# First layer: the three expert tiles of a step as one group, one operation per engine

### What is the reference?

```python
xn = _layernorm(x)
# half 1, _L0_attn_ref: recurrence over the tokens of a batch
k, v, r = projections of mixes of xn and xn shifted by a token     # r = sigmoid(...)
wkv = scan: exp weights, running maximum pp, running sums aa, bb
s = einsum('bth,oh->bto', r * wkv, W_o)
# half 2, _L0_ffn_ref: xn2 = rms_norm(xn) * scale
ids = argmin(_dist2(xn2, centroids))
for e in range(8):
    h = einsum('bsd,dh->bsh', xn2, up_w[e])        # 128 -> 512
    a, g = split(h, 2)
    y = einsum('bsh,hd->bsd', a * silu(g), down_w[e])   # 256 -> 128
    out = where(ids == e, y, out)
x = x + s * silu(out + xn)
# second layer: block attention and a routed attention, not touched
```

### Which lines change?

The three tiles of a step become one group. The up-products of the three tiles go to three neighbouring PSUM banks (one set, where there were two single banks in turn), the transposes of the three to one bank, the down-products of the three to another. The tanh, the two VectorE operations, the copy after the transposes, the copy of the result, the skip addition, the load of the tokens and the store are one instruction each for all three tiles; only the scaling by row factors and the loads of the up weights stay single. Gate, hidden and scaled-token buffers are single, the transposed tokens and the results double. A group's stages are a step apart: scaling, transposes and copy in its first step, up-products, tanh and VectorE operations in the next, down-products, copy and skip addition in the one after, the store in the fourth. On ScalarE the exponentials of the recurrence now come first in a step. The gathering of the first rows for the second layer starts one step later (22 for 21).

```diff
...
@@ -180,15 +180,13 @@
         NQ = 4
         TPS = 3
         NUP = 4
-        G = NQ * TPS
+        NG = NST // TPS
+        NXS = 4
         FIRST = 11
-        END = FIRST + NST // TPS
-        OFF = TPS * (NQ - FIRST % NQ) % G
-        H0 = -(-FIRST // NQ)
-        LAST = 6
+        END = FIRST + NG
         EARLY = FIRST - 4
         LAGD = 1
-        TAKE = 21
+        TAKE = 22
         OPEN = NT // NCH + NE
         assert NST * NCH * NE == 9 * HID and NST % TPS == 0 and END + 3 >= B + 6
 
@@ -245,10 +243,10 @@
         done = sb("chunks_done", [P, NST])
         tile_expert = sb("tile_expert", [P, NST], i32)
 
-        xs_t = [sb(f"xs_t{i}", [P, ROW]) for i in range(G)]
-        xsT = three("xsT", [P, P])
-        gate, hid, xsr = ([work[:, (3 * k + i) * HID:(3 * k + i + 1) * HID] for i in range(3)] for k in range(3))
-        ys_t = three("ys_t", [P, D])
+        xs_t = [sb(f"xs_t{i}", [P, TPS, ROW]) for i in range(NXS)]
+        xsT = two("xsT", [P, TPS, P])
+        gate, hid, xsr = (work[:, 3 * k * HID:3 * (k + 1) * HID].rearrange("p (i c) -> p i c", i=TPS) for k in range(3))
+        ys_t = two("ys_t", [P, TPS, D])
 
         v_ = [sb(f"values{i}", [P, SEQ]) for i in range(NQ)]
         rtanh = two("rtanh", [P, SEQ])
...
@@ -319,7 +317,9 @@
         s_rwkv = sem("rwkv_ready")
         s_so = sem("s_in_psum")
         s_s = sem("s_kept")
-        psU, psX, psY, psO = PS[0:2], PS[2:4], PS[4], PS[5]
+        psU = psU_banks.rearrange("p (i x c) -> p i x c", i=TPS, x=2)
+        psX, psY = (PS[k][:, 0:TPS * P].rearrange("p (i c) -> p i c", i=TPS) for k in (3, 4))
+        psO = PS[5]
         psK, psR, psV = PS[6][:, 0:SEQ], PS[7][:, 0:SEQ], PS[7][:, SEQ:]
         psT, psD, psP = PS[0:2], PS[2:4], PS[4]
 
@@ -331,16 +331,9 @@
         def runs(t):
             return not isinstance(t, int) or 0 <= t < B
 
-        def tile(quad, p, turn, k):
-
-            place = TPS * p + turn - k + OFF
-            h, q = quad - H0 + place // G, place % G
-            t = G * h + q
-            return None if isinstance(t, int) and not 0 <= t < NST else (t, h, q)
-
-        def arrivals(h, q):
-
-            return 16 * (G // 3 * h + q // 3 + 1)
+        def group(s, k):
+
+            return s - FIRST - k if 0 <= s - FIRST - k < NG else None
 
         def run(eng, step, first=0):
 
@@ -397,31 +390,31 @@
             sp.dma_start(down[:, :], down_w).then_inc(s_we, 16)
             sp.wait_ge(s_scat, 16 * NT)
 
-            def load(t, h, q):
-                after(sp, s_xsr, t - 2)
+            def load(g):
+                after(sp, s_xsr, g - 1)
                 apart(sp)
-                after(sp, s_skip, t - G + 1)
+                after(sp, s_skip, g - NXS + 1)
                 apart(sp)
-                sp.dma_start(xs_t[q][:, :], xs_dram[bass.ds(t * P, P), :]).then_inc(s_xs[q % 3], 16)
-
-            def store(t, h, q):
-                sp.wait_ge(s_skip, t + 1)
+                sp.dma_start(xs_t[g % NXS][:, :, :], xs_dram[bass.ds(g * TPS * P, TPS * P), :].rearrange("(i p) c -> p i c", p=P))\
+                  .then_inc(s_xs[g % 2], 16)
+
+            def store(g):
+                sp.wait_ge(s_skip, g + 1)
                 apart(sp)
-                sp.dma_start(ys_dram[bass.ds(t * P, P), :], ys_t[q % 3][:, :]).then_inc(s_ys[q % 3], 16)
+                sp.dma_start(ys_dram[bass.ds(g * TPS * P, TPS * P), :].rearrange("(i p) c -> p i c", p=P),
+                             ys_t[g % 2][:, :, :]).then_inc(s_ys[g % 2], 16)
 
             expert_registers = [sp.alloc_register(f"up_expert{i}") for i in range(TPS)]
 
-            def load_up(t, h, q):
+            def load_up(t):
                 after(sp, s_up, t - NUP + 1)
-                sp.load(expert_registers[q % TPS], tile_expert[0:1, bass.ds(t, 1)])
-                e = sp.snap(expert_registers[q % TPS], min_val=0, max_val=NE - 1)
+                sp.load(expert_registers[t % TPS], tile_expert[0:1, bass.ds(t, 1)])
+                e = sp.snap(expert_registers[t % TPS], min_val=0, max_val=NE - 1)
                 apart(sp)
-                sp.dma_start(up[q % NUP][:, :], up_w[:, bass.ds(e * 2 * HID, 2 * HID)]).then_inc(s_upl[q % NUP], 16)
-
-            for t in range(3):
-                load(t, 0, t)
+                sp.dma_start(up[t % NUP][:, :], up_w[:, bass.ds(e * 2 * HID, 2 * HID)]).then_inc(s_upl[t % NUP], 16)
+
+            load(0)
             sp.wait_ge(s_tab, 1)
-            load_up(0, 0, 0)
 
             def load_weights():
                 l1_w, out_b, bo, br, wr, wo = last_weights
...
@@ -493,12 +484,9 @@
                 after(pool, s_so, t - 1)
                 pool.tensor_tensor(rwkv[q % 2][:, :], num[q % 2][:, :], den[q % 2][:, :], ALU.mult).then_inc(s_rwkv, 1)
 
-            def skip(quad, p, turn):
-                now = tile(quad, p, turn, 5)
-                if now:
-                    t, h, q = now
-                    pool.wait_ge(s_y, t + 1)
-                    pool.tensor_tensor(ys_t[q % 3][:, :], ys_t[q % 3][:, :], xs_t[q][:, 0:D], ALU.add).then_inc(s_skip, 1)
+            def skip(g):
+                pool.wait_ge(s_y, g + 1)
+                pool.tensor_tensor(ys_t[g % 2][:, :, :], ys_t[g % 2][:, :, :], xs_t[g % NXS][:, :, 0:D], ALU.add).then_inc(s_skip, 1)
 
             rsqrt(0, 0)
             rsqrt(1, 0)
...
@@ -570,16 +558,15 @@
                     rsqrt(2 + s, 0)
                 if s in (2, 3, 4):
                     rsqrt(s - 1, 1)
-                skip(quad, p, 0)
                 if 3 <= s < 3 + 2 * NCH:
                     scatter((s - 3) // 2, (s - 3) % 2)
-                skip(quad, p, 1)
                 first_tokens(s)
                 if runs(m[0]) and not early(m[0]):
                     products(pool, *m)
                 if runs(d[0]):
                     divide(*d)
-                skip(quad, p, 2)
+                if group(s, 2) is not None:
+                    skip(group(s, 2))
                 if runs(w[0]):
                     weigh(*w)
             run(pool, step)
@@ -764,18 +751,13 @@
                 dve.wait_ge(s_th, t + 1)
                 dve.scalar_tensor_tensor(num[q % 2][:, :], rtanh[q % 2][:, :], 1.0, num[q % 2][:, :], ALU.add, ALU.mult).then_inc(s_q, 1)
 
-            def experts(quad, p, turn):
-                now = tile(quad, p, turn, 3)
-                if now:
-                    t, h, q = now
-                    c = Chain(dve, s_gch, 1, t)
-                    dve.wait_ge(s_gate, t + 1)
-                    after(dve, s_dn, t - 2)
-                    g, u = gate[q % 3], psU[q % 2]
-
-                    c(dve.scalar_tensor_tensor(g[:, :], g[:, :], 1.0, u[:, HID:], ALU.add, ALU.mult))
-                    dve.tensor_tensor(hid[q % 3][:, :], u[:, 0:HID], g[:, :], ALU.mult).then_inc(s_hid, 1)
-                    c.end()
+            def experts(g):
+                c = Chain(dve, s_gch, 1, g)
+                dve.wait_ge(s_gate, g + 1)
+                c(dve.scalar_tensor_tensor(gate[:, :, :], gate[:, :, :], 1.0, psU[:, :, 1, :], ALU.add, ALU.mult))
+                after(dve, s_dn, g)
+                dve.tensor_tensor(hid[:, :, :], psU[:, :, 0, :], gate[:, :, :], ALU.mult).then_inc(s_hid, 1)
+                c.end()
 
             statistics(0)
             statistics(1)
@@ -831,12 +813,10 @@
                     exponents(*e)
                 if s in (0, 1):
                     statistics(2 + s)
-                experts(quad, p, 0)
                 if runs(w[0]):
                     quotient(*w)
                 if s in (0, 1):
                     factors(2 + s)
-                experts(quad, p, 1)
                 if s in (2, 4, 6, 8):
                     route(s // 2 - 1)
                 if runs(m[0]):
@@ -845,7 +825,8 @@
                     place(s // 2 - 1)
                 if s == 8:
                     table()
-                experts(quad, p, 2)
+                if group(s, 1) is not None:
+                    experts(group(s, 1))
                 if runs(m[0]):
                     if early(m[0]):
                         products(dve, *m)
@@ -902,31 +883,27 @@
                 act.copy(S[:, bass.ds(t * TB, TB), :],
                          psO[:, 0:TB * D].rearrange("p (a n) -> p a n", a=TB)).then_inc(s_s, 1)
 
-            def experts(quad, p, turn):
-                now = tile(quad, p, turn, 0)
-                if now:
-                    t, h, q = now
-                    act.wait_ge(s_xs[q % 3], arrivals(h, q))
-                    after(act, s_fx, t - 2)
-                    act.activation(xsr[q % 3][:, 0:D], xs_t[q][:, 0:D], ACT.Identity, scale=xs_t[q][:, D:D + 1]).then_inc(s_xsr, 1)
-                now = tile(quad, p, turn, 1)
-                if now:
-                    t, h, q = now
-                    act.wait_ge(s_fx, t + 1)
-                    after(act, s_up, t - 2)
-                    act.activation(xsT[q % 3][:, :], psX[q % 2][:, 0:P], ACT.Identity, scale=scale_c[:, 0:1]).then_inc(s_xsT, 1)
-                now = tile(quad, p, turn, 4)
```

(145 more changed lines are left out.)

3 lines of the change are left out of this document (2 added, 1 removed).

### What does the profiler show before the change?

One profiled execution on the slowest core, in us unless ns is written; L12 is line 12 of the kernel. 1 busy time (PEld: TensorE's weight loads), 2 busy tenths in 40 slices (PEclk: granted clock), 3 DMA queues, 4 the chain that ended last, 5 costly groups with the idle time before them and its releaser, 6 DMA issues.

```text
span 1199.2 us, 29232 instructions
## 1 busy us (share of the span) xinstructions
PE 1061.0 (88%) x8890; PEld 711.9 (59%) x8890; DVE 957.6 (80%) x2144; ACT 868.2 (72%) x2186; POOL 789.8 (66%) x1147
## 2 busy tenths in 40 slices
PE   2666369999986799999999999999999999999986
PEld 1545258898874455565555565556555565556643
DVE  6768989999994687878878887888787887888861
ACT  2555248877772488888888888888888788888874
POOL 4476678787883556776667766776677666776631
PEclk9766679999996699999999999999999999999988
DMA  9411135555552223322333233322332232323310
GB/s 258 101 39 37 34 88 162 149 156 158 143 146 67 59 69 89 86 74 66 93 79 85 65 80 82 93 68 71 90 87 73 66 89 78 90 66 77 84 33 11
DMA packets 158400, 106.17 MB, mean 89 GB/s; under 512 B 74216, under 2 KB 138408, under 8 KB 158120
## 3 DMA queue, kind: packets, MB, share of 16 engines
q1 hardware_dynamic: 154152, 95.80, 30.8%
q0 software_dynamic: 4096, 8.53, 2.5%
HBM read 72.69 MB, written 31.47 MB: 87 GB/s over the span
## 4 chain that ended last, share of the span: by engine, by line
PE 52%; issue 5%; ACT 4%; DVE 4%; DMA 2%; SPq 1%; POOL 1%; another core or an unknown queue 0%; DVEq 0%; POOLq 0%
PE PS L1956 8%; PE PS L1946 6%; PE PS L2021 5%; PE PS L1928 5%; PE PS L2043 5%; ACT PT L1802 4%; PE PS L2035 3%; DVE bm L1592 3%; PE PS L1998 3%; PE PS L2008 3%; PE PS L1898 3%; PE PS L1970 3%; PE PS L1986 3%; PE PS L2052 2%; PE PS L1906 1%
## 5 line engine op out<-in xcount | busy, mean ns | idle before, releaser
L1592 DVE TENSOR_REDUCE bm<-PS 128x16 f32<-128x1024 f32 x256 | 312.4, 1220 | 35.4 <-PE PS L1928 28.4
L1802 ACT ACTIVATE PT<-PS 128x1024 f32<-128x1024 f32 x256 | 262.0, 1024 | 23.8 <-PE PS L1946 20.4
L1956 PE MATMUL PS<-PT,rows 128*32 128x256 f32 x2048 | 138.6, 388 | 2.2 <-ACT OT L1807 2.2
L1481 POOL TENSOR_TENSOR Pr<-Pr,linv 128x512 f32<-128x512 f32 x128 | 131.6, 1039 | 5.0
L1776 ACT ACTIVATE Pr<-PS,nmf 128x256 f32<-128x256 f32 x256 | 117.1, 473 | 0.3 <-DVE nmf L1612 0.3
L1612 DVE TENSOR_REDUCE nmf<-PS 128x4 f32<-128x1024 f32 x64 | 78.4, 1225 | 46.7 <-PE PS L2021 46.7
L1946 PE MATMUL PS<-QS,KS 51*128 51x256 bf16 x1024 | 100.0, 274 | 12.3 <-ACT PT L1802 5.4
L1928 PE MATMUL PS<-KS,QS 48*128 48x256 bf16 x1024 | 101.5, 277 | 9.5 <-DVE bm L1592 6.4
L482 POOL DMA_INDIRECT xs_dram<-rows,slot x64 | 65.3, 1021 | 40.5 <-DVEq L715 22.8
L1021 PE MATMUL PS<-S,wmix 128*128 128x256 f32 x192 | 69.4, 448 | 17.7 <-DVE diff L743 16.6
L1956 PEld LDWEIGHTS PS<-PT,rows 128*32 128x32 f32 x2048 | 54.7, 109 | 46.5 <-issue 19.6
(11 more groups left out here) (253 smaller groups left out, 2822.6 us busy)
## 6 DMA issues: line engine op xcount, KB each, us to landing
up<-in_up_w SPq DMA_DIRECT2D x72, 256.0 KB, 2.9
wsel<-in_qkv_w SPq DMA_DIRECT2D x128, 96.0 KB
parts_dram<-parts SPq DMA_DIRECT2D x32, 384.0 KB
QS<-parts_dram SPq DMA_DIRECT2D x64, 96.0 KB
KS<-parts_dram SPq DMA_DIRECT2D x64, 96.0 KB
xs_dram<-zero_t SPq DMA_DIRECT2D x1, 4752.0 KB, 26.4
xs_t<-xs_dram SPq DMA_DIRECT2D x72, 66.0 KB, 2.0
ys_dram<-ys_t SPq DMA_DIRECT2D x72, 64.0 KB, 2.8
```

The costliest lines, as they stand in the source:

```text
L1481: pool.tensor_tensor(Pr[i][:, qt, :, :], Pr[i][:, qt, :, :], linv[:, i, qt, :].unsqueeze(2).broadcast_to([P, 2, SEQ]), ALU.mult).then_inc( ...
L1592: dve.tensor_reduce(bm[:, i // 2, :, 2 * (i % 2):2 * (i % 2) + 2, :].rearrange("p q r b -> p r q b"), bS.rearrange("p (r q b k) -> p r q b ...
L1802: act.activation(PT[i % 4][:, :, :], shifted_bank(t, i).rearrange("p (r k) -> p r k", r=2), ACT.Exp).then_inc(s_exp, 1)
L1956: last = pe.matmul(bC[j * VC:(j + 1) * VC, 0:SEQ], V2[q][:, kt, 4 * g + j, :], PT[(2 * g + j // 2) % 4][:, j % 2, kt * SEQ:(kt + 1) * SEQ] ...
```

### How long did it take before?

| what | value |
|---|---|
| time, median of 3 | 1186.43 us |
| span of the profiled execution | 1199.2 us (it was profiled apart from the three timed runs; it has no timed value of its own) |
| TensorE busy, share of the span | 1061.0 us, 88% |
| VectorE busy | 957.6 us, 80% |
| ScalarE busy | 868.2 us, 72% |
| GpSimd busy | 789.8 us, 66% |
| up-products of the experts (line 1074) | from 173.8 to 363.2 us |
| tanh of one tile, 128x256 (line 929) | mean 385 ns |
| scaled copies of one tile, 128x128 (lines 911, 917, 923) | mean 407, 365 and 275 ns |
| VectorE reduction of 128x1024 out of PSUM (line 1592) | mean 1220 ns |
| ScalarE exponential of 128x1024 (line 898) | mean 1058 ns |

### What did the forecast say?

It took TensorE and VectorE as both full in steps of 7.9 us, TensorE-bound afterwards at 7.5 to 7.6: 7.7 us gained, 1 us lost at the end, net 6.7, so 1179.7 us, range 1172 to 1187.

### What happened to the run time?

New time over old: 0.9887, so faster.

The changed kernel takes 1172.97 us (median of four, 1171.33 to 1179.1), the kernel before 1187.58 us in the same set of runs; ratio 0.9887, 95% interval 0.986 to 0.9913, which is a gain of 10 to 17 us with 13.4 in the middle. In the later sets of runs the kernel before had medians of 1183.97 to 1185.11 us, so 12 us is as good a figure.

A forecast was written before the change was run, and what follows sets the result against it.

The forecast's parts named there:

- TensorE keeps all its matmuls, 7.41 us, and that is the floor after the change: Expert steps: up-products, projections, transposes, down-products and output projection sum to 7.41 us on TensorE, the floor after the change.
- Steps of 7.5 to 7.6 us: Step 11 to about 32: TensorE-bound steps of 7.5 to 7.6 us after 7.9, gaining 22 x 0.35 = 7.7 us.
- What bounds the kernel: Step 11 to about 32: TensorE and VectorE both busy, 29.6 and 29.4 of 30 us; ScalarE and GpSimd have 6 spare.
- Some 0.5 us of VectorE's step goes away: VectorE's six expert operations, about 2.49 us a step, become two of 1.9 us together; VectorE falls to about 7.2 us.
- In the last steps 1 us lost: Last four expert steps: with the recurrence running out the loop is exposed and the last store comes later, 1 us lost.
- The single set of banks makes a loop of 5.8 us, inside a step: Three hidden banks: products 2.75, tanh about 0.85, VectorE operations 1.9, hand-overs 0.3 us, with 4.7 us other TensorE work between.
- The in-order queues line up badly, about 1193 us: Slower case, chance 0.10: tanh behind exponentials, scaling just before transposes, loop through VectorE's recurrence; steps 8.2 us, about 1193 us.

The follow-up runs named there:

- Relieving VectorE alone: Kernel before with VectorE's reciprocal over 128 of its 256 columns: 1180.67 us, ratio 0.9954.
- relieving TensorE alone: Kernel before with the second product of the receptance projection (the previous token's part) left out: 1186.49 us, ratio 1.0014.
- both together: Kernel before with the reciprocal over 128 of 256 columns and the receptance projection without its second product: 1179.95 us, ratio 0.9959.

### Why was the prediction right in direction and short in size?

The forecast was 1179.7 us, within 1172 to 1187, faster with 0.74. The time is 1172.97 us, 1 us inside the lower end of the range, and the gain 13.4 us (12 against the later runs of the kernel before) where 6.7 was forecast. The floor after the change was seen rightly; what held the kernel before above it was not, and that the range still covers the result is in part luck.

The main cause: in the kernel before a loop of hand-overs, 7.89 us long, set the undisturbed steps: ScalarE's tanh of a tile, behind it the exponentials and the scaling of a tile's tokens, TensorE's transpose, its register load of 0.77 us in front of up-products, two rounds of up-products, and the tanh again. VectorE's own work, 7.69 us, stood right below it and set the longer steps with work for the second layer. The change takes both away: grouped, with the exponentials first and the register load in front of the transposes, TensorE waits for nobody between 225 and 265 us, VectorE needs 6.85 us, and the step is TensorE's 7.38 us of matmuls. The number that shows it: with the tiles still one by one, but VectorE's reciprocal over 128 of 256 columns and ScalarE's exponential over 96 of 256, the stretch from the first up-product to the second layer took 185.0 us, as the changed kernel's 186.0, for 197.7 before; with the half reciprocal alone it took 194.6. Which part of the change cuts the loop is shown only as far as this: the exponentials moved without the grouping gave steps of 8.29 us, the grouping without the move 9.04 us.

- "TensorE keeps all its matmuls, 7.41 us, and that is the floor after the change": right. The step came to 7.38 us, and with one product less (0.43 us) it fell to 6.99.
- "Steps of 7.5 to 7.6 us": this is the term that was mis-sized. I added a margin for gaps, and there were none. From the first up-product's start to the last one's, less the width of the last tile or group, the mean step went from (189.3 - 0.8) / 23.7 = 7.95 to (175.4 - 2.6) / 23 = 7.51 us: 0.44 us per step and not 0.35, over 23.7 steps and not 22, 10.4 us for the 7.7 forecast. The stretch as a whole shrank by 11.7 us. Group by group, 7.3 us of it came in the fourteen steps up to 300 us and 3.2 us in the five after them, where VectorE also works for the second layer.
- "What bounds the kernel": half right. Both engines looked full (29.6 and 29.4 of 30 us), but TensorE's busy time covered 0.5 us of gaps per step. Relieving VectorE alone (0.8 us) left the undisturbed step at 7.9 us, relieving TensorE alone (0.43 us) too, and both together as well (stretch 194.6, 199.8 and 195.0 us). The loop through ScalarE, an engine 79% busy there, and the register load on TensorE's sequencer, which no busy column counts, were not seen.
- "Some 0.5 us of VectorE's step goes away": right, the operations gave 2.34 - 1.81 = 0.53 us. A second term was missing: VectorE's denominator operation, 804 ns before and 418 after, no longer waits for a GpSimd instruction (with GpSimd's product of the numerator cut to 16 columns it took 416 ns in the kernel before too). That is another 0.33 us, 7.69 - 0.53 - 0.33 = 6.83 us (6.85 measured). It is not a sure gain. With the two operations cut into six again, the denominator starts 0.03 us behind GpSimd's product, takes 0.97 us, and the kernel 1182.62 us; with that product made small as well, 1174.9 us.
- "In the last steps 1 us lost": it was not. From the start of the last three tiles' up-products to the second layer it took 14.7 us before (356.9 to 371.6) and 13.3 after (347.4 to 360.7), 1.4 us less. Only the last tile's own distance grew, from 8.4 to 10.6 us, since its up-products now start with its group's.
- "The single set of banks makes a loop of 5.8 us, inside a step": it is inside. In an undisturbed step of the changed kernel the up-products start at 242.47, VectorE's second operation ends at 248.58 (6.1 us, 0.25 of them a wait for the down-products), and the next up-products start at 249.85, 1.3 us later.
- "The in-order queues line up badly, about 1193 us", the way to the slower side: it did not come, but only by the place of one block. With ScalarE's exponentials behind the expert operations, where they stood before, the changed kernel took 1210.99 us; and moving them to the front without grouping made the kernel before 7.9 us slower.
- Left open: what each link of the loop is worth by itself. No run moves the register load or shortens the exponential with nothing else changed, and none puts VectorE's old load back onto the changed kernel.
- The second layer has no part in it: 808 to 816 us in all profiles but that of the kernel before.

### What carries over to other kernels?

When relieving the busiest engine does not move the step, and relieving the second busiest does not either, follow one hand-over from engine to engine until it returns to itself: each engine's program order is part of the way, an engine 20% idle can be in it, and so can a register load that no busy column counts. Check every wait that a trace names against the code: here it named a VectorE operation that the instruction doesn't wait for. Read the step on the engine that you ask about, since one that catches up shows its own work (7.69 us) while the others keep the loop's pace (7.9 us). Compare counts of instructions and distances from start to start rather than busy shares, and move order and grouping together: here either order was worth 8 to 38 us with the wrong grouping.

### What did the hardware show that was not expected?

- A VectorE operation with two SBUF inputs, 128x256, took 0.41 us when it began with a GpSimd product, and 0.80 to 0.97 us when it began 0.03 to 0.2 us behind one of 0.73 us; begun together, VectorE went first and GpSimd took 0.99 for 0.73 us.
- TensorE's recorded busy time hides gaps: 29.64 of 30 us with 211 matmul records, 30.00 with 227, both at a granted clock of 1.00, and also 30.00 with 219 where the step was 7.61 us.
- A register load on TensorE's sequencer took 0.77 us (24 of them, 762 to 992 ns). Behind a wait it left a gap of 0.23 us in the matmuls (0.54 us with 0.43 us less of matmuls in front of it); where the sequencer was ahead it left none.
